# Expert pairs planned from a partial count and started inside the attention loop; loads reordered; one small product split in four

### What is the reference?

```python
# x [128, 32, 256], ctx [128, 257, 256]; 16 heads of 16
x = x + attention(layernorm(x), ctx)          # cross attention, 32 queries on 257 keys, per batch
x = x + ssd(layernorm(x))                     # recurrent layer; its output is that of the first batch over a norm
z = layernorm(x).reshape(4096, 256)
logits = z @ w_router                         # 8 experts, top 2 of each token, softmax of the two
for e in range(8):
    h = silu(z @ w_gate[e]) * (z @ w_up[e])   # 704 wide
    out = out + gates[:, e:e+1] * (h @ w_down[e])
return x + out
```

### What was edited?

The two parts become one block of instructions. A first plan is made from the counts after 27 of the 32 tiles (`CUT` = 26); it fixes the experts of the first 20 pairs (`NA`), which take only tokens of those 27 tiles. Pair 0 is gathered and its weights are split during the last attention tile. What is left of the last tiles (the rest of attention's output, the recurrent part, the router, the places, the plan of the last 8 pairs and the singles) is put, step by step, between the steps of pairs 0 to 13 (`ending_a`, `ending_b`; those of TensorE and in part VectorE are shown). The down weights are no longer kept in SBUF: for each pair or single, high and low halves come together from HBM (1536 KB) into one of two buffers. The pair loop is written out. The product with `sel` becomes four products of 32 columns of `px`. At the start, two constants are gone (`er`, `ep`), and the key and value weights are loaded before the other parameters; keys are computed before queries.

```diff
 NTILE = NPAIR + NSLOT
-assert NSLOT % 2 == 1 and NPAIR % 2 == 0 and NTILE <= P and 2 * FL == P
+CUT = NT - 6
+NA = ((CUT + 1) * P * TOPK - E * (2 * P - 1) + 2 * P - 1) // (2 * P)
+NB = NPAIR - NA
...
-            load_x(0)
-            sp.dma_start(con[:, :], cond).then_inc(con_in, 16)
-            sp.dma_start(par[:, :], pard).then_inc(par_in, 16)
-            load_ctx(0, 0)
-            sp.dma_start(ctl, ctxl).then_inc(ctl_in, 16)
-            load_mask(0, 0)
-            load_x(1)
-            for b in range(1, TB):
-                load_ctx(0, b)
-                load_mask(0, b)
...
+            def load_early_table():
+
+                sp.wait_ge(z3_out, 16 * (CUT + 1))
+                sp.wait_ge(x2_out, 16 * (CUT + 1))
+                sp.wait_ge(blank_out, 16)
+                sp.wait_ge(slots_out, 32 * (CUT + 1))
+                sp.dma_start(early_tab[:, :, :], table.rearrange("(p n) c -> p n c", p=P)[:, 0:E * TPE, :]
+                             ).then_inc(tab_in, 16)
...
+            def load_down(e, s):
+                sp.dma_start(dd[s].bitcast(F32).unsqueeze(1),
+                             d_split.rearrange("p (e n) -> p e n", e=E)[:, bass.ds(e, 1)]).then_inc(dd_in[s], 16)
+
+            def load_pair(p):
+
+                if p == NA:
+                    sp.wait_ge(info_done, 3)
+                e = nc.sync.value_load(pair_expert(p), min_val=0, max_val=E - 1)
+                if p == 0:
+                    sp.wait_ge(twin_out, 16)
+                    sp.wait_ge(v_ready, B)
+                if p == 1:
+                    sp.wait_ge(o_ready, B)
+                at_least(sp, yp_ready, 2 * (p - 1))
+                load_down(e, p % 2)
...
+            load_x(0)
+            sp.dma_start(con[:, :], cond).then_inc(con_in, 16)
+            load_ctx(0, 0)
+            o = PCOL["wv"][1]
+            sp.dma_start(par[:, 0:o], pard[:, 0:o]).then_inc(wkv_in, 16)
+            sp.dma_start(ctl, ctxl).then_inc(ctl_in, 16)
+            sp.dma_start(par[:, o:], pard[:, o:]).then_inc(par_in, 16)
+            load_ctx(0, 1)
+            load_mask(0, 0)
+            load_mask(0, 1)
+            load_x(1)
+            for b in range(2, TB):
...
-            sp.wait_ge(o_ready, B)
-            sp.wait_ge(px_done, 2 * B)
-            sp.wait_ge(twin_out, 16)
-            for e in range(E):
-                sp.dma_start(wd[:, e].rearrange("p c d -> p (c d)").bitcast(F32),
-                             d_high[:, e * FC * D:(e + 1) * FC * D]).then_inc(wd_in, 16)
-            tile(NT), tile(NT + 1)
...
+            sp.wait_ge(info_done, 1)
+            for p in range(NPAIR):
+                load_pair(p)
+                if p == 4:
+                    store_z3(NT - 2)
+                if p == 11:
+                    store_z3(NT - 1)
...
-                mm(RP, px[:, b % 2].rearrange("p k n -> p (k n)"), cst("sel")).then_inc(o_ready, 1)
+                for k in range(2 * NH):
+                    last = mm(RP[k * Q:(k + 1) * Q], px[:, b % 2, k, :], cst("sel"))
+                last.then_inc(o_ready, 1)
...
                     turn_c(*((i, b - 1) if b else (i - 1, TB - 1)))
+                    if b == 3 and isinstance(i, int) and i == NT - 1:
+                        turn_pair(0, 0)
...
+            def body2(p, s):
+                chunk(p, s, 0)
+                chunk(p, s, 1)
+                ending_a(p)
+                if p > 0:
+                    down_pair(p - 1, 1 - s)
+                if final(p):
+                    turn_z(0, 0)
+                else:
+                    turn_pair(p + 1, 1 - s)
+                chunk(p, s, 2)
+                chunk(p, s, 3)
+                ending_b(p)
+                chunk(p, s, 4)
+                chunk(p, s, FULL)
+
+            def ending_a(p):
+
+                if p == 0:
+                    pe.wait_ge(lg_done, NT - 2)
+                    sum_a(NT - 2)
+                    expand_last(NT - 1)
+                if p == 1:
+                    pe.wait_ge(norm_done, NT - 1)
+                    pe.wait_ge(chosen_done, NT - 1)
+                    project_out(NT - 1)
+                if p == 2:
+                    project_y(NT - 2)
+                if p == 3:
+                    project_dt(NT - 1)
+                if p == 4:
+                    router(NT - 2)
+                if p == 8:
+                    turn_y(NT - 1)
+                if p == 10:
+                    turn_z3(NT - 1)
+                if p == 12:
+                    pe.wait_ge(chosen_done, NT + 1)
+                    mm(M[:, 0:E], ones, chosen[:, :]).then_inc(cnt_ready, 1)
+
...
+            def ending_b(p):
+
+                if p == 0:
+                    sum_decay_and_rank(NT - 2, NT - 3)
+                if p == 1:
+                    pe.wait_ge(x1_done, NT)
+                    turn_y(NT - 2)
+                if p == 2:
+                    pe.wait_ge(x2_done, NT - 1)
...
+                return ins
+
+            def gate(t, s):
+                if isinstance(t, int) and t == 0:
+                    pe.wait_ge(hf_done, CHUNKS)
...
                         take_ynT(i - 2)
                     if runs(two[0]):
                         take_values(*two)
+                    if b == 1 and isinstance(i, int) and i == NT - 1:
+                        high_a(0)
+                    if b == 3 and isinstance(i, int) and i == NT - 1:
...
+            def high_a(p):
+
+                if p == 0:
+                    act.wait_ge(info_done, 1)
+                if p == NA:
+                    act.wait_ge(info_done, 3)
+                e = nc.scalar.value_load(pair_expert(p), min_val=0, max_val=E - 1)
+                if p == 0:
+                    act.wait_ge(w_in, 16 * 2 * E)
...
+                if isinstance(i, int) and i == NT - 2:
+                    plan_early(b)
+                if b == 2 and isinstance(i, int) and i == NT - 1:
+                    low_a(0)
...
+            def ending_a(p):
+
+                if p == 0:
+                    weigh(NT - 1)
+                    attention_out(NT - 1)
+                if p == 1:
+                    residual1(NT - 1)
+                    statistics2(NT - 1)
+                    place(NT - 3)
+                if p == 2:
+                    residual2(NT - 2)
+                if p == 3:
+                    soft_in(NT - 1)
...
+            def body2(p, s):
+                ending_a(p)
+                if final(p):
+                    take_z(0, 0)
+                else:
+                    low_z(p + 1, 1 - s)
+                for k in (2, 3):
+                    gate_up2(p, k)
+                    low_h(p, s, k)
+                ending_b(p)
+                gate_up2(p, 4)
+                gate_up2(p, FULL)
+                low_h(p, s, 4)
+                low_h(p, s, FULL)
+                if not final(p):
+                    early(p + 1, 1 - s)
...
 
-                col = G.value_load(info[0:1, 0, bass.ds(p, 1)], min_val=0, max_val=TCOL - 2)
-                G.tensor_copy(dst, tab[:, bass.ds(col, 2), :]).then_inc(done, 1)
+                col = G.value_load(info[0:1, 0, bass.ds(p, 1)], min_val=0, max_val=E * TPE - 2)
+                rows = early_tab if p < NA else tab
+                G.tensor_copy(dst, rows[:, bass.ds(col, 2), :]).then_inc(done, 1)
+
+            def placed(p):
+
+                return (CUT + 1) * P if p < NA else TOK
 
...
+                    pool.wait_ge(info_done, 3)
+                    pool.wait_ge(tab_in, 32)
                 pair_owners(gi[:, s], p, gi_done)
...
             def body2(p, s):
-                if not (isinstance(p, int) and p >= NPAIR - 2):
+                if p == 0:
+                    add_bias(NT - 1)
+                if p < NPAIR - 2:
                     gather_pair(p + 2, s)
-                if isinstance(p, int) and p == NPAIR - 2:
-                    pool.wait_ge(info_done, 2)
+                if p == NPAIR - 2:
                     pool.wait_ge(z_ready, NPAIR - 1)
                     gather(0, 0)
                     gather(1, 1)
```

More of the change, by code:

```diff
@@ new lines, in perceiver @@
+        g1, hT = cut("x", 0, (2, NH, F), (2, FC, P))
+        gw = [[g0[:, h], g1[:, h]] for h in range(2)]
+        uw = [u1[:, h] for h in range(2)]
+        zT = cut("z0", 0, (2, NH, P), (2, NH, P))
+        G2, Y2, Z2 = [SC[0], V_[:, :], SC[1]], [SC[2][:, 0:D], SC[3][:, 0:D]], PT[:, :]
+        GB, UB = SCORES[:, 0:2, :], KM[:, :, :]
+        HB, YB, ZB = [V_[:, :], SC[2]], SC[3], PT[:, :]
+        gi_done, oi_done = sem("gi_done"), sem("oi_done")
+        zg_in = [sem(f"zg_in{s}") for s in range(2)]
@@ L294, in steps @@
                 tile(i)
-            for i in range(NT - 3, NT + 3):
+            for i in range(NT - 3, NT):
                 tile(i)
@@ L304, in with_pieces @@
                 tile(i, i - 4)
-            for i in range(4 + PIECES, NT + 3):
+            for i in range(4 + PIECES, NT):
                 tile(i)
@@ L310, in following, with pair_expert, expert_of, of @@
```

(267 more changed lines are left out.)

1160 lines of the change are left out of this document (511 added, 649 removed).

### Where does the old version spend its time?

One profiled execution on the slowest core, in us unless ns is written; L12 is line 12 of the kernel. 1 busy time (PEld: TensorE's weight loads), 2 busy tenths in 40 slices (PEclk: granted clock), 3 DMA queues, 4 the chain that ended last, 5 costly groups with the idle time before them and its releaser, 6 DMA issues.

```text
span 1461.8 us, 53485 instructions
## 1 busy us (share of the span) xinstructions
PE 1386.2 (95%) x15880; PEld 1247.5 (85%) x15881; DVE 1060.1 (73%) x4197; ACT 952.9 (65%) x2677; POOL 775.4 (53%) x1345
## 2 busy tenths in 40 slices
PE   6989999999999999999999999749999999999997
PEld 5768888888888888888888888539999999998997
DVE  3557778778788788877877877737666667666774
ACT  4636777767776777767776767316666666666764
POOL 3424655665665665565566555233555554554664
PEclk9979999999999999999999999759999999999999
DMA  5212454464343333333334332423444444444554
GB/s 189 68 39 72 151 177 133 144 195 137 90 124 93 100 118 96 95 117 106 94 99 117 94 88 53 188 71 73 105 108 104 98 96 99 107 104 120 134 154 95
DMA packets 98517, 162.45 MB, mean 111 GB/s; under 512 B 18960, under 2 KB 61456, under 8 KB 98288
## 3 DMA queue, kind: packets, MB, share of 16 engines
q1 hardware_dynamic: 82768, 142.85, 31.7%
q0 software_dynamic: 15680, 18.76, 7.7%
HBM read 131.13 MB, written 31.65 MB: 111 GB/s over the span
## 4 chain that ended last, share of the span: by engine, by line
PE 83%; issue 3%; DMA 2%; ACT 2%; DVE 2%; POOL 1%; POOLq 0%; ACTq 0%; DVEq 0%; SPq 0%
PE all_p L1649 26%; PE k L427 19%; PE v_p L427 11%; PE m L427 10%; PE sc L427 6%; PE v_p L493 4%; PE pt L493 3%; PE m L513 2%; DMA par<-zbuf,gi 1%; PE all_p L1658 1%; ACT wd L736 1%; POOL gi L2092 0%; PE all_p L1747 0%; ACT room L1784 0%; DMA out<-par,oi 0%
## 5 line engine op out<-in xcount | busy, mean ns | idle before, releaser
L1649 PE MATMUL all_p<-room 128*128 128x256 f32 (+1 forms) x2634 | 416.6, 292 | 2.3 <-issue 1.5
L1649 PEld LDWEIGHTS all_p<-room 128*128 128x128 f32 x2634 | 364.4, 192 | 5.2 <-issue 3.0
L736 ACT ACTIVATE wd<-v_p 128x512 f32<-128x512 f32 x256 | 152.8, 597 | 199.9 <-PE k L427 174.1
L760 ACT ACTIVATE wd<-wd,nmx 128x257 f32<-128x257 f32 x512 | 255.7, 503 | 35.3 <-DVE nmx L907 30.9
L907 DVE CUSTOM_DVE_ANT_0 wd<-sc,wd 128x257 f32<-128x257 f32 x512 | 191.2, 421 | 61.4 <-PE sc L427 57.8
L1376 POOL TENSOR_TENSOR ctx_lo<-wd,ctx_hi 128x516 fp32r<-128x516 f32 x128 | 166.3, 1299 | 114.8 <-ACT ctx_hi L736 114.8
L2074 POOL DMA_INDIRECT out<-par,oi x56 | 91.0, 1626 | 153.5 <-DMA out<-par,oi 83.7
L427 PE MATMUL k<-ctx_hi,wkh 128*128 128x256 f32 x512 | 159.8, 312 | 1.3 <-POOL ctx_lo L1376 0.9
L1649 PE MATMUL all_p<-wd,room 128*128 x796 | 153.6, 288 | 7.0 <-DVE room L1940 4.1
L427 PE MATMUL k<-ctx_lo,wkh 128*128 128x256 f32 x512 | 145.6, 284 | 0.0
L427 PE MATMUL k<-ctx_hi,wkl 128*128 128x256 f32 x512 | 145.3, 284 | 0.0
(11 more groups left out here) (212 smaller groups left out, 3544.6 us busy)
## 6 DMA issues: line engine op xcount, KB each, us to landing
wd<-in_ctx SPq DMA_DIRECT2D x128, 258.0 KB, 2.8
room<-d_low SPq DMA_DIRECT2D x43, 768.0 KB, 4.4
wd<-in_mask SPq DMA_DIRECT2D x512, 32.1 KB, 1.7
wd<-in_wd SPq DMA_DIRECT2D x24, 256.0 KB
d_high<-wd SPq DMA_DIRECT2D x24, 256.0 KB
d_low<-wd SPq DMA_DIRECT2D x24, 256.0 KB
wd<-d_high SPq DMA_DIRECT2D x8, 768.0 KB, 9.3
wg<-in_wg SPq DMA_DIRECT2D x8, 704.0 KB
```

What stands on the lines that cost most here:

```text
L736: return nc.scalar.activation(out, in_, ACT.Copy, **kw)
L760: nc.scalar.activation(pr[:, g, :], sm[:, g, :], ACT.Exp, bias=nmx[:, g:g + 1], scale=-1.0, accum_out=rsum[:, g:g + 1]).then_inc(exp_done, 1)
L1649: return nc.tensor.matmul(out, lhsT, rhs, start=start, stop=stop)
```

### How long did it take before?

| | |
|---|---|
| time, median of 3 runs | 1462.12 us (1459.31 to 1463.61) |
| the profiled execution's own time | 1463.53 us, span 1461.8 us |
| PE busy | 1386.2 us, 95% |
| DVE busy | 1060.1 us, 73% |
| ACT busy | 952.9 us, 65% |
| POOL busy | 775.4 us, 53% |
| chain that ended last | PE 83%, issue 3%, DMA 2%, ACT 2%, DVE 2% |
| HBM | 131.13 MB read, 31.65 MB written |

### Did it help?

New time over old: 0.9803, so faster.

The kernel after takes 1433.14 us (median of 8 runs, 1429.7 to 1436.87) against 1462.41 us of the kernel before: ratio 0.9803, 95% interval 0.9787 to 0.9818. That is 29.3 us less, where I had forecast 44 us less (1418 us, range 1404 to 1433); the measured time lies just above the top of that range. The profiled execution took 1428.62 us, less than any of the 8, so differences between its trace and the one before come out near 35 us instead of 29.

The account below looks back on a forecast made before the run. TensorE was taken to bound the kernel nearly everywhere except the start and the changeover. Sum: 1462 - 39.5 - 2 - 3 - 7 + 6 + 2 = 1418.5 us; predicted 1418 us, range 1404 to 1433.

Parts of the forecast that it names:

- the changeover: From 930 to 982 us: keeps 12.5 us of TensorE work, laid between pairs, and drops about 39.5 us.
- the waits between the engines: Endings between pairs make in-order engines wait for one another: perhaps 0.4 us in each of 14 pairs, 6 us given back.
- the small product in four blocks: Product with `sel` in attention batches: 0.25 us becomes 0.15, 0.1 us saved 128 times, 13 us at best, say 7.
- The start: Before TensorE's first product: bytes that must land fall from about 2.8 MB to 1.4 MB, some 4 us less, perhaps 3 kept.
- the slow first pairs: First 18 us of pairs, at clock 0.91 with 128 matmuls against a steady 147, should lose another 2 us.
- the joint: From the last softmax to pair 0: costs about 2 us.
- TensorE's work in the endings: In the 930 to 982 us hole: 24.47 busy us at clock 0.51, about 12.5 us at full clock, kept between pairs.
- The down loads: In each pair: 1536 KB land in 9 us, double buffered, against 12.7 us a pair, so they should not hold it.
- the strongest risk: Down weights late under the gathers, 14.5 us a load: 1.8 us more in each of 28 pairs, about 1469 us; slower 0.03.

### Why was the prediction wrong?

The forecast was 44 us less (1462 to 1418 us); 29.3 us were measured. The direction was right. The main cause of the measured gain is one that I had called small, and the changeover, which was to bring most, brought little: the step that failed is the 6 us that I had put on the waits between the engines, where the runs showed 22 us or more.

**Main cause: the small product in four blocks, 21 us.** With this edit alone the kernel before took 1441.75 us instead of 1462.72 us. I had read 0.25 us from its issue to the next group, guessed 0.15 us for eight narrow records, and then put 7 us on it, half of the bound of 13. The error is in the size: the product fell to 0.18 us, but the unchanged group of 32 narrow records ahead of it fell from 0.58 to 0.47 us too, and the steady interval from batch to batch by 0.157 us, which is 20 us over 128 batches. I had priced the instruction alone and not the group before it, whose interval it also sets.

**The start, 4 to 7 us.** I had said that half of the first bytes would go from in front of the first product and that 3 us of it would stay. TensorE's first wait fell by 1.9 us only (10.2 to 8.3). When it ended, 2.7 MB had moved in the kernel before (269 GB/s for 10.2 us) and still 2.1 MB in the kernel after (253 GB/s for 8.3 us), where I had counted on 1.4 MB. The rest came in the first batches. The first batch's product with `sel` came 5.0 us sooner than in the kernel before, and the 13th 4.0 us sooner than in the kernel with the small product alone (124.6 and 128.6 us). With the old order of loads put back in the kernel after it took 1440.16 us instead of 1433.14 us, 7.0 us more. The direction was right and the term too small. That 7.0 us is more than the traces' 4 or 5: with the old order in the new kernel the second batch came at 40.9 us, and in the kernel before at 38.5 us, so the rest of the change suits the old order less than the old code did. Why was not tried.

**The changeover: the step that failed.** I had said that the 52 us hole would shrink to 12.5 us of TensorE work and that the endings, the steps of the last tiles laid between the pairs, would cost 6 us in waits. The hole did close, but from the 125th of the 128 attention batches to the end the profiled kernel gained only 11.2 us, where this part of my sum (with 2 us each for the slow first pairs and for the joint) said 33.5. Counted from one pair's transposes of its rows z to the next pair's: up to pair 1 the forecast was about 52 us less, and 43.5 were gained; in pairs 1 to 15 it was 12.5 + 6 = 18.5 us more, and 31.3 were lost; behind them 1.0 us was lost, where I had nothing. Three sizes were wrong.

- TensorE's work in the endings. I had multiplied the hole's 24.47 busy us by its clock of 0.51. Between the last attention product and the first pair TensorE did nothing but endings in the kernel before, and its window (columns: window, us, busy and count by engine, granted clock, DMA share, GB/s) gives 21.53 x 0.50 = 10.8 us:

```profile
932.30:979.40 47.10, 21.53 (x78) 14.74 (x74) 21.94 (x139) 4.79 (x17) 12.21 (x19) 0.50 0.48 180
```

With only TensorE's ending matmuls put back among the pairs, on old data and without waits, 1406.19 us became 1411.22 us, 5.0 us. Busy time in a hole full of waits is not work. This error made the forecast too slow, not too fast.

- The waits. Without any endings (the later pairs and singles then take their blocks from the first plan) the kernel took 1406.19 us, 26.9 us less than the full one. Less TensorE's 5.0 us, 21.9 us are the price of the small steps on ScalarE, VectorE and GpSimd, in place of my 6. In the traces of pairs 1 to 15 it is more, 25.7 us (223.9 against 198.2 us), as the kernels without these steps lose 4 to 6 us behind pair 15. The steps run in order, ahead of the silu, the gate-times-up and the splits that the same engines owe to the pair, and TensorE is only three chunk banks ahead of them. The switches of ScalarE's function table are 4.7 us of it (1428.42 us with copies in place of the exponentials). The rest, some 17 us, I put down to the serial steps of VectorE, such as 16 plan steps of 0.2 us in one piece with a TensorE wait of 2.7 us behind them, and to GpSimd, which stands 16.4 us around the start of pair 1 for a statistic of VectorE before it may scatter (the line below; ScalarE then waits 3.3 us for GpSimd's index copy behind it). The traces show both, but neither was taken away by itself, so this split is not shown.

```profile
940.67 0.20 POOL L2175 TENSOR_TENSOR rs<-mv,con 128x1 f32<-128x1 f32 x1 [16.41 <-DVE mv L1511]
```

- The joint. I had put 2 us on it. The stretch up to pair 1 came out 8.5 us longer than the forecast, and with the endings left out it is hardly shorter (27.0 us instead of 27.6). TensorE stands 3.1 us there before the first matmuls of pair 0, and its granted clock from 907.9 to 919.1 us is 0.61. What would shorten it was not tried.

The Trainium skill, "ScalarE: Activation LUTs", section "What ACT_TABLE_LOAD costs", gives about 1283 ns for the load and about 1380 ns of drain. The load agrees with 1.28 us in this trace. The drain does not show: the load starts 0.02 us after the work before it and the next instruction starts 1.29 us after the load's start. Here the measurement decides, and it fits the fall of 2.2 us in two pairs that lost two loads each; a third such pair gave its time to the next one.

**The down loads.** I had said that 1536 KB in 9 us, double buffered, would not hold a pair. They landed in 6.7 us (9.3 at most), and no engine's waits in the trace name them. Yet with half of each load the kernel took 1425.51 us, 7.6 us less: the wait for the scatter beside the load is 3.1 us then instead of 3.9, and ScalarE must wait for that scatter before it can take the next product. I put the 7.6 us down to this route; the traces, 2.9 us apart, place only a part of them. The route was not the one that I had named as the strongest risk, and it cost 7.6 us, not the whole gain. The Trainium skill, "DMA: Bandwidth & Descriptors", section "Queues, rings and completion order", says that each DMA engine takes turns between its queues packet by packet; the longer scatter beside a longer load agrees with that.

**The sum.** The product was worth 14 us more than forecast, the start 1 to 4 us; the changeover, from the last tile on, gave 22 us less in the traces. By the medians it gave less still: 21.0 us of the product and 7.0 us of the order leave about 1 us of the 29.3, and with 4 or 5 us for the start it is 3 to 4, as a difference of several medians good to a few us only. That the time came out 15 us from the forecast and not further is luck in part: the too small product term hid more than half of what the changeover lacked.

### What carries over to other kernels?

- When a serial tail is woven into a busy stage, price it by the engines that do its small steps, not by the bottleneck engine: here 5 us were work of the bottleneck and 22 us its waits for in-order neighbours. Six table loads of 1.28 us gave 4.7 us of their 7.7 back when they went.
- Busy time times clock overstated the work in a stretch full of waits, here 10.8 us for 5.0. Look for the same kind of instructions in a dense stretch and read their intervals there.
- A small matmul with full-width weights between narrow ones can cost more than its own interval; look at the interval of the group before it too, and multiply by how often it runs.

### What was not expected of the hardware?

- Splitting a product of 128 weight columns and 32 moving columns into four of 32 weight columns, with four times the instructions, shortened it from 0.25 to 0.18 us, and the narrow group ahead from 0.58 to 0.47 us, without any change to that group.
- GpSimd waited 3.1 us for the landing of a scatter-add of 128 rows beside loads of 768 KB (DMA share 0.45) and 3.9 us beside loads of 1536 KB, at a DMA share of only 0.57.
